# More pair sums on GpSimd and later narrow stretches in the last head group of an attention block

### What does this kernel compute?

```python
qkv = h @ qkv_w + qkv_b
q, k, v = split into heads          # (B, H, L, HD)
scores = jnp.einsum('bhqd,bhkd->bhqk', q, k) / jnp.sqrt(jnp.float32(HD))
attn = jax.nn.softmax(scores, axis=-1)
a = jnp.einsum('bhqk,bhkd->bhqd', attn, v)
a = a @ proj_w + proj_b
x = x + msa_gate[:, None, :] * a
...  # second norm, fc1, gelu, fc2
```

### What was edited?

In the last group GpSimd now adds the pairs 0 to 5, and TensorE sums only the tiles 12 to 15 directly. The six pairs share the four `pair` buffers, so the fifth and sixth wait until the first two were summed. The narrow stretch of the last group moves from behind score 2 of an even tile to behind score 0 of the odd tile that follows, two scores later; what it holds per tile stays. The first sums of the last group into `den_ps` are now those of pair 0, instead of the direct sums of tile 2.

```diff
-LAST_PAIRS = (0, 2, 4, 5)
-LAST_PAIR_AT = {0: 4, 2: 8, 4: 12, 5: 16}
-FIRST_DIRECT = 2
+LAST_PAIRS = (0, 1, 2, 3, 4, 5)
+LAST_PAIR_AT = {0: 4, 1: 6, 2: 8, 3: 10, 4: 12, 5: 16}
...
-    return p % 4 if s < LAST else LAST_PAIRS.index(p)
+    return p % 4 if s < LAST else LAST_PAIRS.index(p) % 4
...
-    return QUADS * (s + 1) if s < LAST else QUADS * LAST + 1
+    return QUADS * (s + 1) if s < LAST else QUADS * LAST + 2
...
-            n = PAIRS * s + pair_slot(s, p) if s == LAST else PAIRS * s + p
+            n = PAIRS * s + (LAST_PAIRS.index(p) if s == LAST else p)
...
-                                            start=(s < LAST and p == 0), stop=(s < LAST and (p, ends) == sum_units(s)[-1]))
+                                            start=(p == 0), stop=(s < LAST and (p, ends) == sum_units(s)[-1]))
...
-                if kt == FIRST_DIRECT:
-                    pe.wait_ge(den_copied, LAST)
...
-                                            start=(kt == FIRST_DIRECT), stop=(kt == NKT - 1))
+                                            start=False, stop=(kt == NKT - 1))
...
-                        key_sums(s, p, False)
+                        key_sums(s, p, LAST_PAIRS.index(p) == 1)
...
-                        if j == 2 and kt % 2 == 0:
+                        if s < LAST and j == 2 and kt % 2 == 0:
                             narrow(s, kt)
+                        if s == LAST and j == 0 and kt % 2 == 1:
+                            narrow(s, kt - 1)
```

### What does the profiler show before the change?

How to read it: one execution, slowest core, us unless ns; L and a number is a source line. 1 busy time by engine, 2 the same in 40 slices (tenths; PEclk the granted TensorE clock), 3 DMA queues, 4 the chain that set the end, 5 groups by cost and what they waited for, 6 DMA issues and landing times.

```text
span 512.2 us, 6638 instructions; the slowest of 8 cores (501.1 to 512.2 us)
## 1 busy us (share of the span) xinstructions
PE 471.8 (92%) x2472; PEld 304.3 (59%) x2472; DVE 310.1 (61%) x532; ACT 217.4 (42%) x387; POOL 161.2 (31%) x140
## 2 busy tenths in 40 slices
PE   2799799999969799999999999999999977999997
PEld 1577587787757554544444444533343676888885
DVE  4556457777738677766676667726920749445333
ACT  2354213222211256655566456666775447232110
POOL 1100001001000077765776577777770100000000
PEclk9799999999998799999999999999999989999999
DMA  7968698934079422216063200007002970000002
GB/s 225 287 185 175 192 279 233 299 129 138 1 189 189 98 58 50 38 43 124 1 129 78 63 1 19 6 1 267 22 2 85 266 245 0 0 1 0 1 1 82
DMA packets 29303, 53.82 MB, mean 105 GB/s; under 512 B 3208, under 2 KB 3272, under 8 KB 29272
## 3 DMA queue, kind: packets, MB, share of 16 engines
q1 hardware_dynamic: 29272, 53.41, 38.1%
HBM read 41.72 MB, written 11.56 MB: 104 GB/s over the span
## 4 chain that ended last, share of the span: by engine, by line
PE 75%; DVE 8%; DMA 8%; ACT 3%; issue 2%; POOL 2%; SPq 0%; POOLq 0%; ACTq 0%; DVEq 0%
PE bank L598 13%; PE bank L556 11%; PE bank L704 11%; PE bank L695 10%; PE bank L846 9%; PE bank L832 7%; PE bank L714 5%; DVE mpart L1105 3%; POOL pair L341 2%; PE bank L522 2%; DMA q_dram<-st 2%; PE bank L644 2%; DMA qs<-mrow 2%; DMA qs<-q_dram 1%; ACT prob L975 1%
## 5 line engine op out<-in xcount | busy, mean ns | idle before, releaser
L1105 DVE TENSOR_REDUCE mpart<-bank 128x1 f32<-128x512 f32 x256 | 161.1, 683 | 78.5 <-PE bank L556 78.2
L341 POOL TENSOR_TENSOR pair<-prob 128x512 f32<-128x512 f32 x112 | 148.3, 1353 | 110.1 <-ACT prob L975 110.0
L975 ACT ACTIVATE prob<-bank 128x512 f32<-128x512 f32 x256 | 132.7, 613 | 84.9 <-PE bank L695 84.5
L556 PE MATMUL bank<-ks,qs 96*128 96x512 f32 x256 | 109.1, 435 | 10.8 <-DMA ks<-k_dram 3.9
L695 PE MATMUL bank<-qs,ks 97*128 97x512 f32 x256 | 93.6, 414 | 1.0 <-ACT prob L975 0.5
L556 PEld LDWEIGHTS bank<-ks,qs 96*128 96x128 f32 x256 | 49.3, 194 | 56.3 <-issue 21.1
L704 PE MATMUL bank<-prob,vs 128*32 128x512 f32 x512 | 64.7, 612 | 0.7 <-ACT prob L975 0.5
L695 PEld LDWEIGHTS bank<-qs,ks 97*128 97x128 f32 x256 | 48.8, 193 | 23.0 <-ACT prob L975 11.8
L502 POOL TENSOR_TENSOR rstd<-var_eps,minus_half 128x1 f32<-128x1 f32 x20 | 12.2, 608 | 139.5 <-DVE var_eps L1055 139.5
L953 ACT ACTIVATE vs<-bank 128x512 f32<-128x512 f32 x16 | 9.6, 598 | 56.4 <-PE bank L598 56.4
L704 PEld LDWEIGHTS bank<-prob,vs 128*32 128x32 f32 x512 | 13.8, 110 | 31.7 <-ACT prob L975 19.1
(11 more groups left out here) (137 smaller groups left out, 636.7 us busy)
## 6 DMA issues: line engine op xcount, KB each, us to landing
ks<-k_dram SPq DMA_DIRECT2D x48, 256.0 KB, 7.0
k_dram<-st SPq DMA_DIRECT2D x16, 512.0 KB, 7.2
w_raw<-in_fc_w SPq DMA_DIRECT2D x8, 1024.0 KB, 12.6
ada<-in_ada_w SPq DMA_DIRECT2D x6, 1024.0 KB, 11.3
x_in<-in_x SPq DMA_DIRECT2D x8, 512.0 KB, 8.9
qs<-q_dram SPq DMA_DIRECT2D x12, 256.0 KB, 7.4
q_dram<-st SPq DMA_DIRECT2D x4, 512.0 KB, 9.8
wk_raw<-in_qkv_w SPq DMA_DIRECT2D x2, 512.0 KB, 9.8
```

The lines of the kernel that those rows point to most:

```text
L341: engine.tensor_tensor(pair[pair_slot(s, p)][:, j, :], prob[2 * p % RING][:, j, :], prob[(2 * p + 1) % RING][:, j, :], ALU.add).then_inc(p ...
L556: nc.tensor.matmul(mx_ps[n % NBANK][:, :], qs[s % 3][0:STACK, j, q * P:(q + 1) * P], ks[s % 2][0:STACK, j, c * CH:(c + 1) * CH], start=Tru ...
L975: nc.scalar.activation(prob[kt % RING][:, j, :], score_bank(HG * n + j)[:, :], ACT.Exp, scale=SCALE).then_inc(exp_done, 1)
L1105: nc.vector.tensor_reduce(mpart[:, jq, c:c + 1], mx_ps[n % NBANK][:, :], AX_X, ALU.max).then_inc(mx_free, 1)
```

### What were the times without the change?

| what | value |
|---|---|
| time, median of 3 runs | 512.8 us (511.07 to 514.65) |
| time of the profiled execution | 513.95 us |
| its span, slowest core (core 7) | 512.2 us |
| spans of the eight cores | 501.1 to 512.2 us |
| PE busy | 471.8 us (92%) |
| DVE busy | 310.1 us (61%) |
| ACT busy | 217.4 us (42%) |
| POOL busy | 161.2 us (31%) |
| mean granted TensorE clock, core 7 | 0.973 of full speed |

### What was predicted before the run?

GpSimd's adds were to limit the last group: first pair near 359 us, two pairs at 8 us to 375, three at 5.0 to 390, group end near 396, about plus 2 us; 514.5 us, range 509.5 to 519.

### What happened to the run time?

Change in run time: +1.1%.

Timed beside the kernel before, the changed kernel took 517.94 us (median of 4 runs, 515.86 to 520.78) against 511.93 us (4 runs, 510.65 to 514.65). The medians differ by 6.0 us. The ratio is 1.0106 with a 95% interval of 1.006 to 1.0153: slower by some 5.4 us (0.0106 x 511.93), at least by 3 us. All ratios here leave out executions in which the cores of one die were slower than the others at a lower granted clock.

A forecast was written before the change was run, and what follows sets the result against it.

The forecast's parts named there:

- TensorE loses two sets of four narrow matmuls, 0.86 us each: In the last group four direct sets become two pair sets, taking about 1.7 us off TensorE's path.
- GpSimd becomes the limiter: In the last group a pair costs GpSimd 5.0 us undisturbed, 8 us beside VectorE, against TensorE's 4.7 us.
- Behind the fifth pair stand exponentials and four tiles, 11 us: After the last group's fifth pair (385 us), exponentials and four tiles of values and direct sums run to near 396 us.
- The group ends near 396 us instead of 394, plus 2 us: The last group ends near 396 us, where before the values ended near 394, leaving about plus 2 us.
- The clearly slower case: Beside VectorE every add costs 2.56 us, adding 4 to 5 us more, 519 us; chance of over 1% slower 0.17.
- The narrow stretches let GpSimd start about 2 us earlier: In the last group the later narrow stretches let GpSimd's adds start earlier, by about 2 us.

### Why was the prediction right in its cause and short in its size?

The prediction was 514.5 us in a range of 509.5 to 519, about 2 us over the kernel before, with 0.77 for a change within 1% and 0.17 for slower. The kernel took 517.94 us, 1.06% over the kernel before: inside the range, on the side that had the smaller chance, though the interval (0.6 to 1.5%) lies on both sides of 1%.

The main cause of the loss: with six pairs GpSimd has 24 adds to do in the last group, and while VectorE prepares the projection's weights beside them they take 2.2 us each on average instead of 1.25 us. GpSimd then has no gap left (28 adds in one block of 47.71 us), exponentials and pair sums wait for it, and the group grows from 51.5 to 56.75 us. With VectorE's late work moved behind the adds, in both kernels, the group shrinks by the change instead, from 50.6 to 47.45 us.

Point by point:

- *TensorE loses two sets of four narrow matmuls, 0.86 us each.* Borne out in the count (2456 matmuls on the page instead of 2472, eight records to a set), but off the path: TensorE has that time and waits it away in front of pair sums, 6.8 us of idle time on the slowest core. Where GpSimd kept up, with the late work moved, the change gave 3.2 us. The moved narrow stretches gave 2.3 us alone (beside the late work), so if the two gains add, about 0.9 us is left for the two sets, not 1.7.
- *GpSimd becomes the limiter.* Right. The fifth pair was expected 43.6 us after the maxima of the group were turned (385 less 341.4, on the core read before) and reached TensorE 44.3 us after it (384.38 less 340.1). That the sum was off by only 0.7 us is in part luck, as its terms were not so close. The first pair was expected 17.6 us after the maxima (359 less 341.4) and was done after 13.5 us on the slowest core (14.5 or 16.5 us on the others), since three of its four adds still took 1.25 to 1.3 us, VectorE having just begun its late work. The second and third pair took 19.1 us where 16 were expected, the fourth and fifth 11.6 us instead of 10.
- *Behind the fifth pair stand exponentials and four tiles, 11 us.* Mis-sized by 1.1 us: TensorE's work there is 12.1 us.
- *The group ends near 396 us instead of 394, plus 2 us.* This is the step that came out too small: 2.1 us were expected (54.6 less 52.5), and the mean over the cores grew by 5.2 us. Of the 3.2 us that were missing, 1.8 are the two sizes above (54.6 to 56.4), 1.0 is the base, and 0.35 comes from two cores with 57.8 us. The base was read on core 7 alone, whose group took 52.5 us, where the mean was 51.5. The three cores with 52.1 to 52.5 us are the three whose granted clock was below full between 340 and 350 us (0.83 on core 7); on the other five it was 1.00. In the profiled execution of the changed kernel no core shows this (1.00 from 330 to 350 us on all eight). Whether the change removes it, or it stayed away by chance, is open.
- *The clearly slower case, every add at 2.56 us beside VectorE, 519 us.* Its price was reached and passed beside VectorE's longer operations, 2.76 us from 350.25 to 369.56 us, but not beside the shorter ones behind them, 1.55 us. The 517.94 us measured are nearer to this case than to the 514.5 us forecast.
- *The narrow stretches let GpSimd start about 2 us earlier.* True: the first add of the group starts 6.4 us after the turned maxima on all eight cores, where it was 7.75 us on five cores before and 9.4 us on the three with the lower clock. They also gave TensorE something of their own: moved alone they shortened the group by 2.3 us, which the prediction had no term for. The total of that kernel did not resolve it (ratio 0.9982, 0.9951 to 1.0013).

That GpSimd and certain VectorE operations take turns is also what the Trainium skill says, in "SBUF — State Buffer", section "Who interferes with whom": an operation of VectorE with two inputs in SBUF (against a GpSimd instruction that reads SBUF), or one that runs in a 2-port mode, contends with GpSimd for a shared pair of ports, and whoever has it holds it for the whole instruction. This trace agrees in kind (adds 2.2 us instead of 1.25, VectorE's operations about 1.0 us longer, one add for one operation); that ports are the reason no run here can show.

The clock probably took a second, smaller part. On core 1 of the changed kernel, TensorE's timeline behind its longest wait:

```profile
362.91 1.94 PE L713 MATMUL bank<-pair,ones 128*32 128x512 f32 x8 [5.33 <-POOL pair L340]
364.77 3.78 PE L694 MATMUL bank<-qs,ks 97*128 97x512 f32 x8
368.48 3.64 PE L703 MATMUL bank<-prob,vs 128*32 128x512 f32 x16
371.90 1.13 PE L713 MATMUL bank<-pair,ones 128*32 128x512 f32 x8
```

After 5.33 us of waiting, eight scores took 3.78 us instead of 2.18 and two sets 3.64 instead of 1.92, 1.7 and 1.9 times as long, near the ratio of the two clock levels, 2.4 and 1.2 GHz. Cores 1 and 6 came out at 57.8 us, the other six at 56.4, although the last add started 47.8 to 47.9 us after the turned maxima on all eight. Core 0 shows that a low clock alone is not enough: granted 0.52 from 360 to 370 us, it still took 56.4 us. Core 4 shows the same of the wait: 5.32 us of it, and 56.4 us. That the clock is what sets cores 1 and 6 apart was read from the traces, and not tested by itself.

### What carries over to other kernels?

Before work is moved to GpSimd, look at what VectorE does in that stretch, and size the work by adds measured beside those operations: here the same add took 1.25 us alone, 1.55 us beside short and 2.76 us beside long operations, and the sign of the change hung on it. Where the two engines take turns, count the other engine's operations: each cost GpSimd about 0.9 us. When the limiter moves to another engine, read the stretch that the sum starts from on all cores: a baseline from the slowest core can carry a delay that the changed kernel need not have, here 1.0 us. Two parts of one change are best run one by one, since here one gave 2.3 us and the other cost 7.6.

### What did the runs show of the hardware?

VectorE being busy does not slow GpSimd by itself. In the kernel before, while VectorE reduces maxima from PSUM, a stretch of 20 us on core 7 reads:

```profile
300.00:320.00 20.00, 19.84 (x118) 9.55 (x116) 14.52 (x25) 12.79 (x25) 14.66 (x12) 1.00 0.04 12
```

VectorE is busy for 14.52 of 20 us, and the 12 adds stand in three blocks of four, the last of which ends just behind the stretch. Each block takes 5.00 us, 1.25 us for an add, as with VectorE idle:

```profile
301.23 5.00 POOL L341 TENSOR_TENSOR pair<-prob 128x512 f32<-128x512 f32 x4 [2.26 <-ACT prob L975]
```

In the last group VectorE works from SBUF to SBUF, and the 14 adds beside it take 2.2 us on average, one for each operation of VectorE. The price is paid on both sides: VectorE's late work ran from 349.35 to 379.45 us beside the adds of the changed kernel, 30.1 us, and from 378.29 to 394.11 us, 15.8 us, without two small operations of about 1 us together that stayed in place, and with GpSimd idle.
